# Relative terms of the second attention in groups of 8 queries and four sides of 32 rows

**Trace summary.** One profiled execution on the slowest core, in us unless ns is written; L12 is line 12 of the kernel. 1 busy time (PEld: TensorE's weight loads), 2 busy tenths in 40 slices (PEclk: granted clock), 3 DMA queues, 4 the chain that ended last, 5 costly groups with the idle time before them and its releaser, 6 DMA issues.

```text
span 715.2 us, 17800 instructions
## 1 busy us (share of the span) xinstructions
PE 700.5 (98%) x7769; PEld 560.0 (78%) x7769; DVE 628.7 (88%) x515; ACT 487.2 (68%) x696; POOL 506.8 (71%) x285
## 2 busy tenths in 40 slices
PE   8999999999999999999999999999999999999988
PEld 7787887888888888888888888888667667878776
DVE  6888999999999999999999999999996467977795
ACT  5578768686776867777686777768653446735682
POOL 2663989999999999999999999996894020054400
PEclk9999999999999999999999999999999999999999
DMA  8411010101101010110101011010003799621101
GB/s 329 149 50 38 22 61 2 60 2 60 60 2 60 2 60 1 60 60 2 61 1 61 6 55 60 1 60 1 2 1 119 237 363 372 246 105 60 60 1 60
DMA packets 15934, 53.93 MB, mean 75 GB/s; under 512 B 1905, under 2 KB 2417, under 8 KB 12529
## 3 DMA queue, kind: packets, MB, share of 16 engines
q1 hardware_dynamic: 15856, 52.80, 20.7%
HBM read 42.38 MB, written 10.42 MB: 74 GB/s over the span
## 4 chain that ended last, share of the span: by engine, by line
PE 76%; DVE 15%; ACT 4%; issue 3%; DMA 2%; POOL 0%; SPq 0%; DVEq 0%; POOLq 0%; ACTq 0%
PE ps L478 20%; PE ps L501 19%; PE ps L522 8%; PE ps L545 7%; PE ps L400 3%; DVE extra L1574 3%; DVE extra L1603 2%; DVE s_buf L1596 2%; DVE ps L1603 2%; PE ps L599 2%; PE ps L456 2%; PE ps L411 2%; PE ps L879 2%; PE ps L392 2%; PE ps L748 1%
## 5 line engine op out<-in xcount | busy, mean ns | idle before, releaser
L1417 POOL TENSOR_TENSOR s_buf<-s_buf,r_all 128x1024 f32<-128x1024 f32 x92 | 195.1, 2159 | 2.4 <-DVE r_all L1616 2.4
L1071 ACT COPY s_buf<-ps 128x1024 f32<-128x1024 f32 x128 | 123.2, 1015 | 31.2 <-PE ps L522 31.2
L1087 ACT ACTIVATE s_buf<-s_buf 128x1024 f32<-128x1024 f32 x128 | 133.8, 1063 | 7.8 <-DVE s_buf L1596 7.8
L1574 DVE TENSOR_REDUCE extra<-s_buf 128x128 f32<-128x2048 f32 x48 | 109.3, 2277 | 4.6 <-ACT s_buf L1071 4.6
L1596 DVE TENSOR_TENSOR s_buf<-s_buf,ps 128x2048 f32<-128x2048 f32 x48 | 106.9, 2283 | 0.5
L1384 POOL TENSOR_TENSOR v_buf<-v_buf,extra 128x512 f32<-128x512 f32 x64 | 80.9, 1296 | 7.9 <-ACT v_buf L1063 7.9
L1603 DVE TENSOR_REDUCE ps<-s_buf 128x128 f32<-128x4096 f32 (+1 forms) x16 | 67.6, 4227 | 15.3 <-ACT s_buf L1087 15.3
L1063 ACT COPY v_buf<-ps 128x512 f32<-128x512 f32 x64 | 37.6, 587 | 63.9 <-PE ps L501 63.1
L522 PEld LDWEIGHTS ps<-q_t,k_t 32*128 32x128 f32 x2048 | 63.0, 186 | 18.7 <-issue 17.3
L522 PE MATMUL ps<-q_t,k_t 32*128 32x128 f32 x2048 | 75.1, 283 | 0.2
L1603 DVE TENSOR_REDUCE extra<-s_buf 128x128 f32<-128x2048 f32 x32 | 72.9, 2277 | 0.9 <-ACT s_buf L1087 0.9
(11 more groups left out here) (275 smaller groups left out, 1483.0 us busy)
## 6 DMA issues: line engine op xcount, KB each, us to landing
rel_scratch<-blocks SPq DMA_DIRECT2D x32, 286.0 KB, 7.8
extra<-in_ctxT SPq DMA_DIRECT2D x8, 1024.0 KB, 4.9
s_buf<-rel_scratch SPq DMA_DIRECT2D x7, 1114.0 KB, 9.3
raw<-in_ctxT SPq DMA_DIRECT2D x7, 1024.0 KB, 4.9
s_buf<-in_Wv SPq DMA_DIRECT2D x2, 1024.0 KB, 9.9
raw<-in_Wq SPq DMA_DIRECT2D x2, 1024.0 KB, 7.1
extra<-in_EvRel SPq DMA_DIRECT2D x1, 2048.0 KB, 11.9
extra<-rel_scratch SPq DMA_DIRECT2D x1, 1114.0 KB, 8.5
```

What stands on the lines that cost most here:

```text
L1071: copy(piece(t, 2 * w + u).rearrange("p e (u n) -> p (e u) n", u=2), ps[:, 2 * u:2 * u + 2, :]).then_inc(s["s_evac"], 1)
L1087: nc.scalar.activation(piece(t, p), piece(t, p), ACT.Exp).then_inc(s["exp_done"], 1)
L1417: pool.tensor_tensor(part, part, spread(r_all, 4), ALU.mult).then_inc(s["attn_pool"], 1)
L1574: nc.vector.tensor_reduce(m_ps if k == 0 else m_next[:, k % 2, :], over_pairs(t, 2 * k, 2), AX.XY, ALU.max).then_inc(s["max_done"], 1)
```

**Timings so far.**

| | before |
|---|---|
| time, median of 3 runs (lowest to highest) | 717.1 us (716.27 to 718.04) |
| span of the profiled execution | 715.2 us |
| busy over the span: PE, DVE, ACT, POOL | 98%, 88%, 68%, 71% |
| PE's share of the chain that ended last | 76% |
| granted TensorE clock, 450 to 618 us | 1.00 |
| DMA share and GB/s, 558 to 563 us | 0.85, 254 |
| DMA share and GB/s, 568 to 573 us | 0.98, 341 |
| DMA share and GB/s, 588 to 593 us | 1.03, 383 |
| DMA share and GB/s, 598 to 603 us | 1.04, 383 |
| stores of relative terms (rel_scratch<-blocks) | 32 issues, 286 KB each, median 7.8 us to landing |
| loads of them (from rel_scratch) | 8 issues, 1,114 KB each, 9.3 us (7 of them) and 8.5 us |

**Reference program.**

```python
r = jnp.arange(S)
rel = jnp.clip(r[:, None] - r[None, :], -MAX_DIST, MAX_DIST) + MAX_DIST
a_q, a_k, a_v = Eq[rel], Ek[rel], Ev[rel]
content = jnp.einsum('bhld,bhmd->bhlm', q, k)
rel_k = jnp.einsum('bhld,lmd->bhlm', q, a_k)
rel_q = jnp.einsum('bhmd,lmd->bhlm', k, a_q)
pos_pos = jnp.einsum('lmd,lmd->lm', a_q, a_k)
attn = jax.nn.softmax((content + rel_k + rel_q + pos_pos) * scale, axis=-1)
out = jnp.einsum('bhlm,bhmd->bhld', attn, v) + jnp.einsum('bhlm,lmd->bhld', attn, a_v)
```

**Modification.** Groups shrink from 16 queries to 8. A group with its four batches now fills 32 rows, and a round has four sides of 32 rows in place of two of 64. The window is 135 table columns, was 143; a round's row has 540 elements, was 572, and a loaded run 533, was 557. A round takes 32 products instead of 16 and four stores instead of two. The position table is shifted for four sides, by four copies where two were.

```diff
-LB = 16
+LB = 8
 LG = P // LB
 WIN = P + LB - 1
 ROWS = J * WIN
@@
 SIDE = B * LB
+SIDES = P // SIDE
@@ slot_landed
-                engine.wait_ge(s[f"rel_out_{n}"], 32 * len(range(n, NROUND, SLOTS)))
+                engine.wait_ge(s[f"rel_out_{n}"], 16 * SIDES * len(range(n, NROUND, SLOTS)))
@@ rel_store
-                first = (n // 4 + kind * C) * LG * GROUP + 4 * (n % 2) * GROUP
-                for side in range(2):
-                    dst = bass.AP(scratch.tensor, first + side * GROUP, [[PITCH, SIDE], [2 * GROUP, 2], [1, ROWS]])
+                first = (n // 4 + kind * C) * LG * GROUP + 2 * SIDES * (n % 2) * GROUP
+                for side in range(SIDES):
+                    dst = bass.AP(scratch.tensor, first + side * GROUP, [[PITCH, SIDE], [SIDES * GROUP, 2], [1, ROWS]])
                     src = staged(n)[side * SIDE:(side + 1) * SIDE]
                     load(dst, src.rearrange("p g j w -> p g (j w)"), f"rel_out_{n % SLOTS}")
@@ relative, TensorE
                 for g in range(2):
-                    for side in range(2):
+                    for side in range(SIDES):
                         for j in range(J):
-                            r = 4 * part + 2 * g + side
+                            r = SIDES * (2 * part + g) + side
                             rows = slice(j * HD, (j + 1) * HD)
                             group = rows_lb[rows, hg, r * LB:(r + 1) * LB, :].rearrange("p l b -> p (l b)")
                             window = P - LB * (r + 1)
@@ position table, VectorE
-            nc.vector.tensor_copy(pos_w[0:SIDE, 0:2 * P - 1], ps[0:SIDE, 0, 0:2 * P - 1]).then_inc(s["pos_done"], 1)
-            nc.vector.tensor_copy(pos_w[SIDE:P, LB:2 * P - 1], ps[SIDE:P, 0, 0:2 * P - 1 - LB]).then_inc(s["pos_done"], 1)
-            dve.wait_ge(s["pos_done"], 2)
+            for side in range(SIDES):
+                part = slice(side * SIDE, (side + 1) * SIDE)
+                nc.vector.tensor_copy(pos_w[part, side * LB:2 * P - 1], ps[part, 0, 0:2 * P - 1 - side * LB]).then_inc(s["pos_done"], 1)
+            dve.wait_ge(s["pos_done"], SIDES)
@@ relative, VectorE
                 for g in range(2):
-                    window = P - LB * (n % 2 * 4 + 2 * g + 1)
+                    window = P - LB * (SIDES * (n % 2 * 2 + g) + 1)
```

More of the change, by code:

```diff
@@ L331, in rel_load @@
                 for n in (4 * u + 2 * kind, 4 * u + 2 * kind + 1):
-                    sp.wait_ge(s[f"rel_out_{n % SLOTS}"], 32 * (n // SLOTS + 1))
+                    sp.wait_ge(s[f"rel_out_{n % SLOTS}"], 16 * SIDES * (n // SLOTS + 1))
                 first = (u + kind * C) * LG * GROUP + LB - 1
@@ L511, in score @@
                 if m == 0:
-                    pe.wait_ge(s["pos_done"], 2)
+                    pe.wait_ge(s["pos_done"], SIDES)
                 else:
@@ L1237, in relative @@
                 if n >= SLOTS:
-                    act.wait_ge(s[f"rel_out_{n % SLOTS}"], 32 * (n // SLOTS))
+                    act.wait_ge(s[f"rel_out_{n % SLOTS}"], 16 * SIDES * (n // SLOTS))
                 copy(staged(n), ps[:, 0:J, 0:2 * WIN].rearrange("p j (g w) -> p g j w", g=2)).then_inc(s["rk_evac"], 1)
@@ L1695, in relative @@
                 if n >= SLOTS:
-                    dve.wait_ge(s[f"rel_out_{n % SLOTS}"], 32 * (n // SLOTS))
+                    dve.wait_ge(s[f"rel_out_{n % SLOTS}"], 16 * SIDES * (n // SLOTS))
                 for g in range(2):
-                    window = P - LB * (n % 2 * 4 + 2 * g + 1)
+                    window = P - LB * (SIDES * (n % 2 * 2 + g) + 1)
                     p_w = pos_w[:, window:window + WIN].rearrange("p (o w) -> p o w", o=1).broadcast_to([P, J, WIN])
```

**Outcome.** New time over old: 1.0212, so slower.

| | before | after |
|---|---|---|
| time, median (lowest to highest) | 716.7 us (716.27 to 718.04, 4 runs) | 731.61 us (730.23 to 733.78, 4 runs) |
| ratio to before, 95% interval | | 1.0212, 1.0196 to 1.0228 |
| span of the profiled execution | 715.2 us | 730.1 us |

The account below looks back on a forecast made before the run. It took TensorE, without gaps from 553 to 586 us, and DMA engines full from about 583 us as bounds. First logits 6 us later, less VectorE's 3.64 us wait, made about 3 us slower: 720.0 us, range 714.5 to 727.0.

Parts of the forecast that it names:

- The step that failed: Fourteen rounds ahead of the first logits, each 0.45 us longer, make those logits come 6 us later.
- The term for the passes: In each of 16 rounds, 32 added TensorE passes; at 18 ns a pass 1.15 us a round, 0.45 us more.
- The forecast's way to 727 us: Strongest way to a worse end: SyncE's queue of store issues holds the loads back, and the kernel takes 727 us.
- The slack: VectorE's third addition waited 3.64 us for its rk part; taken off the 6 us delay, leaving about 3 us.
- The bytes: About 0.9 of 18 MB less stored and loaded: 2.5 us off the DMA work ahead of VectorE's third addition.
- SyncE's issues: 32 added store issues of about 0.75 us: some 20 us more for SyncE in a stretch of 46 us.
- the escape that the forecast named: On SyncE, a store of half the size might issue faster, so the loads would not be held back; no size given.
- The hold-up that it feared: The added store issues on SyncE could hold the loads back by a few microseconds.
- The position copies: The copies that shift the position table lie where VectorE has time; no cost was counted.

**Why the prediction was wrong.**

It forecast 720.0 us (714.5 to 727.0), slower. The kernel took 731.61 us, where the kernel before took 716.7. A round is the run of short products by which TensorE makes the relative terms of one part; there are 16, 14 of them ahead of the first logits, and the change gives each of them 64 passes through TensorE where it had 32.

- **The main cause** of the loss is the number of TensorE's instructions: 64 passes a round where there were 32. With the products alone cut in two, stores and bytes untouched, the kernel took 732.15 us; with the old tiles and the old number of streamed columns, but 64 passes a round, 731.80; with half of the new products left out, 718.62. The number costs twice. The passes take longer, a round 1.09 us instead of 0.74. And while the DMA engines are full, TensorE stands still in the middle of rounds, 7.7 us in four gaps, because its next instructions haven't come: they arrive in packets of 256, and after each gap TensorE goes on 1.4 us after a packet has landed. TensorE is through with 256 instructions in 4.4 to 5.5 us here, and the next are ready only 6.6 to 7.6 us after it began them; in the kernel before it took 7.0 us or more. With half the bytes stored and loaded the gaps shrank to 0.9 us and the kernel took 723.35 us.
- **The step that failed** was that the first logits, those of the first head group, come 6 us later. They came 11.7 us later. The term for the passes, 0.45 us a round (its own 1.15 less 0.74 is 0.41), was nearly right, 0.35, at 17 ns a pass for the 18 of the estimate. Its reason, that smaller tiles overlap better, the runs don't single out, for on the old tiles 64 passes of half the columns cost 18 ns each too. The sum had no term for instructions coming late: 5.2 us of gaps, 1.0 us for starting the broken rounds again and 1.3 us of slower clock ahead of the first logits, 2.5 us of gap behind them. The forecast's way to 727 us went by SyncE's queue, which TensorE outlasted here.
- **The slack** of 3.64 us, by which VectorE waited for a load in the kernel before, was counted as a full deduction from that delay. But the wait stood ahead of VectorE's third addition (it adds the loaded relative terms to the logits, once for each head group), and not ahead of the first. Two rounds of TensorE lie between the first and the second logits, with the fourth gap, of 2.48 us, and a stretch at the lower clock (0.50 from 603.07 to 606.48 us), so that VectorE's second addition came 15.2 us late and waited 3.39 us for TensorE, which it hadn't before. What the load's wait gave back ahead of the third addition (13.1 us late) was lost again ahead of the last, where VectorE waited 1.72 us for the logits: 14.9 us.
- **The bytes**, 2.5 us expected as a gain ahead of VectorE's third addition, gave none. The 0.9 MB behind the 2.5 us count all eight loads, of which two are issued only after the one that this addition waits for. The DMA engines were also full ten microseconds earlier than the forecast read: in the kernel before their share was 1.01 from 573 to 578 us and 1.04 from 578 to 583, and the first of TensorE's gaps lies at 572. And stores of half the size brought no speed: with the stores alone cut in two the DMA engines moved 348 GB/s from 583 to 600 us where they had moved 378, VectorE's third addition, which waits for its load, started 2.9 us later and the kernel took 721.72 us. With the new transfers and half of the products left out, that addition still waited for its load and started 1.3 us later than before, not 2.5 us earlier.
- **SyncE's issues** were expected at about 20 us more. They took 10.9 us more, 40.7 us for 64 where 32 took 29.8, since the median issue of a half-sized store took 0.506 us instead of 0.882; the escape that the forecast named, that a smaller store issues faster, held in part. The hold-up that it feared came as well: the load that VectorE's third addition needs was issued 5.8 us later. It set no time here, because TensorE was later still. With the stores alone cut in two it did: SyncE issued without a pause from 583 us on, the load ahead of the last logits left 4.7 us later, and the kernel lost 5.7 us, part of it by a lower clock after TensorE's wait for that load.
- **The position copies** cost nothing that the trace shows, as forecast: both kernels are alike up to 550 us.

Shown are that the gaps stand at multiples of 256 instructions, that each ends 1.4 us after a packet of instructions has landed, that they come with more instructions, and that they shrink when the DMA engines have room. Shown too is that the packet is late because it starts late, 3.7 to 5.2 us after TensorE began the 256 instructions before, where earlier in the same trace it was 0.8 to 1.9 us. Not shown is what holds its start back: whether it queues behind data or is asked for late. The DMA share alone doesn't say, for in the kernel before the start came after 1.5 to 2.8 us at a share of 1.00 to 1.05. The share of the 8.3 us between the gaps themselves, the clock after them and the transfers' own weight wasn't separated.

**What to carry to other kernels.**

Count instructions, not only columns: a product cut in two took two passes of 17 to 18 ns instead of one of 23, whether 72 or 135 columns streamed in each. Where many short matmuls meet full DMA engines, leave a term for instructions that come late, and look in TensorE's timeline for "issue" gaps inside a run of like products, at multiples of 256 instructions; compare the time that TensorE takes over 256 instructions with the time until the packet of the next ones has landed. Take a saving in bytes at the rate of the transfers that remain: 5% fewer bytes in pieces of half the size brought nothing.

**What the runs showed of the hardware that was not expected.**

- Streams of short passes ran at 16 to 18 ns a pass in three forms: 32 passes of 135 columns on sixteen 32 by 32 tiles took 0.51 to 0.53 us and 64 took 1.09, 64 of 143 columns on such tiles 1.12, and 64 of 72 columns on 32 by 64 tiles 1.15. Passes of 143 columns on 32 by 64 tiles took 23 ns.
- TensorE can starve for instructions in the middle of a run without waits, at places that the program fixes: for 0.6 to 3.0 us at a time with the DMA share at 0.91 and more, for 0.3 and 0.6 us with it at 0.7 to 0.8. It went on 1.3 to 1.5 us after a 16 KB packet of its instructions had landed.
- After some of these gaps the granted clock fell from 1.00 to its lower level, 0.50: after 2.13 us (mean 0.78 from 573 to 578 us) and after 2.99 us (mean 0.63). After gaps of 1.34 and 1.77 us it stayed at 1.00, and so it did after another gap of 2.13 us, in the second logits of the kernel with the products alone cut in two; the length of the last gap doesn't tell alone.
- Splitting the stores of 286 KB into 143 KB took the DMA engines from 378 GB/s at a share of 1.04 to 348 GB/s at 1.00 (583 to 600 us), with SyncE issuing without a pause.
- A store whose destination pattern began with a dimension of 4 moved at 96 to 102 GB/s at a DMA share of 0.27 to 0.29.
